# One core, conditioned attention: the transpose of z by VectorE 32x32 blocks and 16 transfers between partitions, from the ninth sequence on

## The edit

For sequences 8 to 31, VectorE turns each 32x32 block of z into a tile of its own right after its normalisation (`block_z`), 16 transfers of 32 partitions x 512 bytes (16 KB each) put the blocks in the partitions where they belong (`move_z`, issued by SyncE, the last thing in its step), and ScalarE and VectorE make the two parts from the moved tile in SBUF in the places of the program where they did from PSUM. The TensorE transposes of these sequences and TensorE's wait for the split ahead of `turn_probs(s, 0)` are gone. Sequences 0 to 7 are turned as before. The load of x waits for `z_blocked` in place of `z_turned`. Two constants now lie in tiles that are free at the start.

```diff
+        z_blocks = sb("z_blocks", [P, HPT, KT, HD])
+        z_turns = sb("z_turns", [P, HPT, KT, HD])
...
             def load_x(m):
-                if m >= GB:
+                if GB <= m < GB + ZD:
                     sp.wait_ge(z_turned, m - GB + 1)
+                elif m >= GB + ZD:
+                    sp.wait_ge(z_blocked, m - GB - ZD + 1)
                 sp.dma_start(z[:, m % GB, :], x[m]).then_inc(x_in[m % GB], 16)
...
+            def move_z(m):
+                sp.wait_ge(z_blocked, m - ZD + 1)
+                if m > ZD:
+                    sp.wait_ge(zT_done, m)
+                for a in range(GB):
+                    for c in range(HPT):
+                        sp.dma_start(z_turns[HD * c:HD * (c + 1), a, :, :].rearrange("p k n -> p (k n)"),
+                                     z_blocks[HD * a:HD * (a + 1), c, :, :].rearrange("p k n -> p (k n)")).then_inc(z_moved, 16)
...
                     store(s - 6)
+                if ZD <= s + 6 < SEQS:
+                    move_z(s + 6)
...
-                if within(s + 5):
+                if s + 5 < ZD:
                     pe.wait_ge(probsT_done, HPT * s) if s > 0 else pe.wait_ge(zT_done, GB + 1)
                     turn_z(s + 5, bank_t)
...
                 if within(s):
-                    if within(s + 5):
+                    if s + 5 < ZD:
                         pe.wait_ge(zT_done, s + 6)
                     else:
                         pe.wait_ge(probsT_done, HPT * s)
...
+            def keep_moved_z(m):
+
+                sc.wait_ge(k_done, GB * (m // GB - 1))
+                sc.wait_ge(v_done, GB * (m // GB - 1))
+                sc.wait_ge(z_moved, 256 * (m - ZD + 1))
+                at = slice((m % GB) * TOK, (m % GB + 1) * TOK)
+                act_fn(zT_hi[(m // GB) % 2][:, :, at].rearrange("p k (a n) -> p k a n", a=GB), z_turns[:, :, :, :].rearrange("p a k n -> p k a n"),
+                       ACT.Copy).then_inc(zhi_done, 1)
+
...
-                if within(s + 5):
+                if s + 5 < ZD:
                     keep_z(s + 5, bank_t)
+                elif within(s + 5):
+                    keep_moved_z(s + 5)
...
+            def block_z(m):
+                ve.wait_ge(z_done, m + 1)
+                if m > ZD:
+                    ve.wait_ge(z_moved, 256 * (m - ZD))
+                V.transpose(z_blocks[:, :, :, :].rearrange("p c k n -> p k c n"), z[:, m % GB, :].rearrange("p (k c n) -> p k c n", k=KT, c=HPT)).then_inc(z_blocked, 1)
+
+            def split_moved_z(m):
+                ve.wait_ge(zhi_done, m + 1)
+                at = slice((m % GB) * TOK, (m % GB + 1) * TOK)
+                par = (m // GB) % 2
+                V.tensor_tensor(zT_lo[par][:, :, at].rearrange("p k (a n) -> p k a n", a=GB), z_turns[:, :, :, :].rearrange("p a k n -> p k a n"),
+                                zT_hi[par][:, :, at].bitcast(F32).rearrange("p k (a n) -> p k a n", a=GB), ALU.subtract).then_inc(zT_done, 1)
+
...
-                if within(s + 5):
+                if s + 5 < ZD:
                     split_z(s + 5, bank_t)
+                elif within(s + 5):
+                    split_moved_z(s + 5)
...
                     normalise_z(s + 6)
+                if ZD <= s + 6 < SEQS:
+                    block_z(s + 6)
```

More of the change, by code:

```diff
@@ L68, in cond_attention @@
         ident_mod = sb("ident_mod", [P, HD])
-        rep_rows = sb("rep_rows", [P, P])
         minus_half = sb("minus_half", [P, GB])
@@ L72, in cond_attention @@
         C_NW, C_NB, C_QB, C_KB, C_SW, C_SB, C_EB, C_MASK = 0, 4, 8, 12, 16, 20, 24, 32
-        norm_b_rep = sb("norm_b_rep", [P, KT, HD])
         q_bias = sb("q_bias", [P, KT])
@@ L120, in cond_attention @@
         vec_rows = yT[0:64, 0:P]
+        norm_b_rep = yT[:, 3 * P:4 * P].rearrange("p (k j) -> p k j", j=HD)
+        rep_rows = probs[2][:, 0:P]
         cond_half = yT[:, P:P + ET * SEQS].rearrange("p (k s) -> p k s", s=SEQS)
@@ L125, in cond_attention @@
         bank_a, bank_b, bank_t, bank_y = pb("bank_a"), pb("bank_b"), pb("bank_t"), pb("bank_y")
+        ZD = 8
         z_banks = [bank_t, bank_y, score[2], score[3]]
@@ L144, in cond_attention @@
         stat1_done, aggr1_done, var1_done, rstd1_done, z_done = (sem(n) for n in ("stat1_done", "aggr1_done", "var1_done", "rstd1_done", "z_done"))
+        z_blocked, z_moved = sem("z_blocked"), sem("z_moved")
         z_turned, zhi_done, zT_done = sem("z_turned"), sem("zhi_done"), sem("zT_done")
```

## What the kernel has to compute

```python
xn = layer_norm(x, norm_w, norm_b)                      # z, with the weights folded into q_w, k_w, v_w
q = (xn @ q_w + q_b).reshape(B, T, H, -1)
k = (xn @ k_w + k_b).reshape(B, T, H, -1)
att = softmax(einsum('bnhl,bmhl->bnmh', q, k) + (1.0 - mask) * -1000000.0, axis=2)
v = ((xn @ v_w + v_b) * src_mask[:, :, None]).reshape(B, T, H, -1)
y = einsum('bnmh,bmhl->bnhl', att, v).reshape(B, T, D)
scale, shift = split(silu(emb) @ emb_w + emb_b, 2)
h = layer_norm(y, sb_norm_w, sb_norm_b) * (1.0 + scale) + shift
out = x + silu(h) @ out_w + out_b
```

## The kernel as it stood

| | |
|---|---|
| profiled execution, its own time | 590.55 us |
| span of the trace | 588.7 us |
| busy: TensorE / VectorE / ScalarE / GpSimd | 554.9 / 474.6 / 347.3 / 153.9 us |
| one step (300.92 to 317.59 us, with `moments_y`) | 16.67 us; TensorE busy 16.67, VectorE 14.71, ScalarE 10.45 |
| the next step (317.59 to 334.26 us, without) | 16.67 us; TensorE busy 16.67, VectorE 14.00, ScalarE 10.45 |
| granted TensorE clock, mean | 0.997 |
| chain of waits that ended last, by engine | TensorE 91%, VectorE 3%, ScalarE 3% |
| packets, data moved | 19867, 37.13 MB |

### Profiler output for the unedited kernel

The page is one execution under the profiler, slowest core; times in us unless marked ns, Lnnn a source line. Parts: engine busy times, 40 slices in busy tenths (PEclk is TensorE's granted clock), DMA queues, the critical chain, the costliest instruction groups (busy, mean ns, idle before and its releaser), DMA issues.

```text
span 588.7 us, 12223 instructions
## 1 busy us (share of the span) xinstructions
PE 554.9 (94%) x4579; PEld 438.2 (74%) x4579; DVE 474.6 (81%) x1048; ACT 347.3 (59%) x1301; POOL 153.9 (26%) x147
## 2 busy tenths in 40 slices
PE   2998989899999999999999999999999999998676
PEld 2676766678787887887888887888877887887454
DVE  5676788888888888988888888988888877888694
ACT  2716576666566656766565656765665656677521
POOL 1031101113333321333333222323333212312235
PEclk9999999999999999999999999999999999999999
DMA  8740321010110211121111211121111100011113
GB/s 245 270 157 19 134 75 62 19 37 19 55 55 20 73 55 55 45 65 55 55 34 41 72 55 56 37 72 55 38 37 55 37 24 33 19 55 37 54 37 107
DMA packets 19867, 37.13 MB, mean 63 GB/s; under 512 B 2049, under 2 KB 2113, under 8 KB 19809
## 3 DMA queue, kind: packets, MB, share of 16 engines
q1 hardware_dynamic: 19696, 36.31, 18.8%
q10 hardware_dynamic: 112, 0.03, 0.0%
HBM read 27.95 MB, written 8.39 MB: 62 GB/s over the span
## 4 chain that ended last, share of the span: by engine, by line
PE 91%; DVE 3%; ACT 3%; DMA 1%; POOL 1%; issue 1%; ACTq 0%
PE bank_b L245 30%; PE bank_a L245 29%; PE bank_t L311 10%; PE score L303 6%; PE bank_y L322 5%; PE bank_t L282 3%; PE bank_y L329 2%; PE bank_y L282 2%; DMA yT<-in_mask_BxS_ff_dram 1%; ACT probs L506 1%; PE bank_a L382 1%; PE bank_t L245 1%; POOL res L620 1%; POOL zT_lo L624 1%; PE bank_y L245 0%
## 5 line engine op out<-in xcount | busy, mean ns | idle before, releaser
L506 ACT ACTIVATE probs<-score,neg_max 128x128 f32<-128x128 f32 x512 | 180.0, 377 | 8.5 <-DVE neg_max L709 8.5
L506 ACT ACTIVATION_READ_ACCUMULATOR probs<-score,neg_max 128x1 f32 x512 | 111.6, 218 | 0.0
L607 POOL TENSOR_TENSOR rstd<-var,minus_half 128x1 f32<-128x1 f32 (+1 forms) x37 | 24.7, 667 | 260.6 <-DVE var L682 207.2
L709 DVE TENSOR_REDUCE neg_max<-score 128x4 f32<-128x512 f32 x128 | 88.5, 692 | 4.4
L706 DVE TENSOR_TENSOR score<-score,mask_row 128x512 f32<-128x512 f32 x128 | 88.5, 691 | 2.0 <-PE score L303 2.0
L311 PE MATMUL bank_t<-ident,probs 128*128 128x128 f32 x512 | 79.1, 277 | 8.7 <-ACT probs L506 6.6
L311 PEld LDWEIGHTS bank_t<-ident,probs 128*128 128x128 f32 x512 | 60.1, 140 | 28.4 <-DVE probsT L714 10.4
L612 POOL TENSOR_TENSOR v<-v,mask_tab 128x512 f32<-128x512 f32 x32 | 42.1, 1315 | 124.4 <-DVE v L698 124.4
L714 DVE COPY probsT<-bank_t 128x512 f32<-128x512 f32 x64 | 44.2, 690 | 28.7 <-PE bank_t L311 28.7
L524 ACT ACTIVATE hT_hi<-late 128x512 fp32r<-128x512 f32 x30 | 19.0, 632 | 76.2 <-DVE late L753 76.2
L512 ACT ACTIVATE probsT<-bank_t 128x512 f32<-128x512 f32 x64 | 37.9, 593 | 35.6 <-PE bank_t L311 35.6
(11 more groups left out here) (151 smaller groups left out, 1147.5 us busy)
## 6 DMA issues: line engine op xcount, KB each, us to landing
z<-in_x_dram SPq DMA_DIRECT2D x32, 256.0 KB, 2.7
res<-in_x_dram SPq DMA_DIRECT2D x32, 256.0 KB, 2.9
out_dram<-res SPq DMA_DIRECT2D x32, 256.0 KB, 2.0
late<-in_L_cond_emb_w_dram SPq DMA_DIRECT2D x2, 2048.0 KB, 7.7
mask_row<-in_mask_BxS_ff_dram SPq DMA_DIRECT2D x8, 256.0 KB, 3.8
y<-in_L_cond_q_w_dram SPq DMA_DIRECT2D x4, 256.0 KB, 7.9
v<-in_L_cond_k_w_dram SPq DMA_DIRECT2D x4, 256.0 KB, 6.9
late<-in_L_cond_v_w_dram SPq DMA_DIRECT2D x4, 256.0 KB, 7.5
```

Of the source, the lines that this page charges most:

```text
L506: last = act_fn(probs[h][:, cols], score[h][:, cols], ACT.Exp, bias=neg_max[:, s % 2, c:c + 1], accum_out=exp_sum[:, s % 2, c:c + 1])
L709: V.tensor_reduce(neg_max[:, s % 2, h * GB:(h + 1) * GB], score[h][:, :].rearrange("p (b n) -> p b n", b=GB), axis=AX_X, op=ALU.max, negat ...
```

## Expected

The transfer loop was to bound the kernel: 0.6 us block transpose, 5.1 us issue, 2.0 to 2.7 us landing, 0.1 us handovers and the engines' rest, middle 16.8 us against 16.67 us; some 4 us over 24 steps gave 595 us, range 578 to 612.

## Timing with the edit

Slower: a run takes 22.5% more time than it did.

The kernel after takes 724.02 us (median of 4 runs, 722.57 to 725.09) against 591.02 us before on the same chip: a ratio of 1.225, 95% interval 1.2214 to 1.2286. The span of the profiled execution is 722.2 us, 133.5 us longer than before.

The account below looks back on a forecast made before the run.

Parts of the forecast that it names:

- the direction: Whole kernel: predicted 595 us, with chances of 0.5 for slower, 0.35 for faster and 0.15 for the same.
- TensorE's gain: Between weighting and k projection: removing z's transpose and switches takes out 0.58 us, step 16.67 to 16.09 us at best.
- The loop as the new limit: Steps with moved z: block transpose, 16 transfers, ScalarE's copy and VectorE's work set the step, 16.8 us, not TensorE.
- block transpose, with its handover to SyncE: VectorE, behind z's normalisation: the new block transpose takes 0.6 us, near the normalisation's 0.55 us on the same shape.
- first start to last start, 15 distances: SyncE's queue: 16 transfers issued one after the other, the last starting 5.1 us after the first.
- landing of the last transfer: End of the 16 transfers: the last lands 2.0 to 2.7 us after its start, as stores and loads do.
- handovers: Between the engines of the loop: handovers add 0.1 us a step.
- ScalarE's copy to the end of VectorE's normalisation: Rest of the loop: 9.56 us in the kernel before, less 0.40 us idle; 0.7 us less in steps without moments.
- loop: Block transpose round to the next: 17.0 to 17.7 us with moments, 16.4 to 17.1 us on average, middle 16.8 us.
- the predicted loss: Each step, waiting on the transfers: about 0.15 to 0.2 us more, or some 4 us over 24 steps.
- small transfers start 0.34 us apart: SyncE's 16 issues: each transfer starts 0.34 us after the one before, as small loads did in the kernel before.
- TensorE's clock: Behind ScalarE's copy: time taken from the kernel before, where TensorE never rests; no term for a lower clock.

## Afterwards

### Why the direction held and the size did not

**The main cause.** The kernel is 22.5% slower because the 16 transfers of each sequence are issued one after the other, 0.63 us apart, and ScalarE's copy waits for the last of them. VectorE's block transpose, the issue, the landing, ScalarE's copy, VectorE's split and the rest of VectorE's step form a closed loop of 22.0 us, where TensorE set a step of 16.67 us before. With ScalarE's copy reading the blocks without waiting for the transfers, and all transfers still made, the kernel took 581.1 us (591.5 us before); with 8 transfers in place of 16, half of z left unmoved, it took 586.3 us.

**TensorE's gain: right in kind, too large.** The prediction took 0.58 us a step for the transpose of z with its switches. With the wait taken away the step fell from 16.67 to 16.25 us, by 0.42 us: the first four products of the k projection, which now follow the weighting at once, then took 1.13 us in place of 0.94 us, so 0.19 us of the 0.58 us did not go with the transposes.

**The loop as the new limit: right, but for TensorE's part in it.** The prediction said that block transpose, 16 issues, landing, ScalarE's copy and the rest of VectorE's step close a loop longer than TensorE's step. The chain of waits after the change runs through all of these, and also through TensorE, which the prediction did not list; the terms other than the issue came out within 0.85 us each. The mean of six steps against the terms of the sum (the middle of a range, the mean over steps with and without the moments):

| term, us a step | predicted | measured |
|---|---|---|
| block transpose, with its handover to SyncE | 0.6 | 0.74 |
| first start to last start, 15 distances | 5.1 | 9.84 |
| landing of the last transfer | 2.35 | 1.78 |
| handovers | 0.1 | 0.10 |
| ScalarE's copy to the end of VectorE's normalisation | 8.63 | 9.47 |
| loop | 16.8 | 21.93 |

(9.84 us is the mean length of 16 issues in those six steps, 10.43 us, less the last one's 0.59 us; 9.47 us is what remains.) By these terms the predicted loss was 0.13 us a step, some 3 us in all, where the prediction wrote 0.15 to 0.2 us and some 4 us; the slip changes nothing.

**The step that failed: "small transfers start 0.34 us apart".** The distance is 0.63 us, and in most steps a single issue of 1.0 to 1.9 us comes on top (16 issues take 10.0 to 11.3 us), so this term is 4.7 us too small, nearly all of the 5.1 us by which the loop was missed. The rows behind it were loads from DRAM on ScalarE's queue: most of 4 rows, and the one of 32 rows was the last, with no issue behind it to show its distance. Three runs looked at the difference. With 16 rows in a transfer in place of 32 an issue took 589 ns against 591: rows do not matter there. From ScalarE's queue it took 612 ns: the queue does not either. With DRAM as the source, 421 ns: the source does, for about 0.17 us. What makes the remaining 0.12 us between 0.46 and 0.34 us wasn't settled; loads of 32 rows from DRAM on ScalarE's queue, which would part the queue from the rows there, were not run. The trace before had a nearer row for that part: four loads of x at the start, issued by SyncE, took 1.88 us, 0.47 us each. They are 16 times as large, and the prediction did not use them.

The Trainium skill, in "DMA: Bandwidth & Descriptors", section "Issuing engines are not separate DMA queues", says that starting transfers from several engines saves only the sequencer's time to start them, "which is usually small relative to the DMA itself". For one of these transfers that time is 0.59 us against a landing 1.8 us after the start; 16 in a row make it the large part here, 9.84 us from the first start to the last against 1.78 us from there to the landing.

**The term that was left out: TensorE's clock.** The prediction took the time of the part of the loop behind ScalarE's copy from a kernel in which TensorE never rested. After the change TensorE waits in each step for a probability tile; behind a wait of 2.96 us its granted clock was 0.59 over 3.38 us, where it had been 1.00, and matmuls of 512 columns took 0.63 us in place of 0.39. Such products and the transposes among them stand in the loop: VectorE waits for what TensorE turns there. Filling the wait with 2.8 us of repeated products made the kernel 23.7 us faster (700.4 against 724.0 us), 1.0 us a step. The Trainium skill, in "TensorE: Matmul & The Clock Gate", section "HAM oscillation — how this bites in real kernels", describes a loop in which each wait for a transfer lets the clock fall, so that the next tile starts slowly every time. By that rule a step that waits for transfers loses more than the wait; the filled wait agrees with it.

**The range, and luck in the direction.** The range of 578 to 612 us allowed for 0.28 to some 0.39 us a transfer (an estimate: 612 us is a loop of about 17.6 us, 0.8 us above the middle, over 15 distances), that is for small deviations around a number read from the wrong kind of row. That the kernel became slower was luck as far as the sum goes: its middle lay 0.13 us above TensorE's step, with 0.7 us of spread in the landing alone, and the landing came out shorter than all of that spread. Less the 4.7 us, the measured loop would be 17.2 us, and some 16.2 us with the clock kept up as well (an estimate from the 1.0 us a step that the filled wait gave back): on either side of the 16.67 us before. The sum did not settle the direction; the size of the error did. A loop that just fails to fit hides nothing: each 0.1 us of distance adds 1.5 us to a step and 36 us to the kernel (15 distances, 24 steps).

### What to carry to other kernels

When work leaves the busiest engine for a path over transfers, add up the closed loop through all the engines that wait for one another, and compare its length with the step; a term that occurs 15 times a step has to be read from a row of the same kind: same source, same size, issued back to back. Here the number of transfers in the loop, and the wait for them, were what cost: 8 starts less, or a copy that did not wait, gave back all of the loss. The one leaves half of z unmoved and the other uses blocks in the wrong places, so they show the price and not the remedy; a copy that comes a step later, with the transfers in flight meanwhile, was not tried. And a wait on the way to TensorE can cost more than its length: here the work behind it ran at the lower clock and lay in the loop, which cost 1.0 us a step.

### What the runs showed of the hardware

A transfer of 32 rows of 512 bytes between partitions took 0.59 us to issue on SyncE's queue, and so did one of 16 rows; on ScalarE's queue one of 32 rows took 0.61 us. With DRAM as the source it took 0.42 us (medians, 16 in a row). One of the 16 in a row could take 1.0 to 1.9 us. The issue of one and the same load of x took 0.58 us right behind the transfers between partitions, 0.42 us right behind those from DRAM, and 0.33 us in the kernel before, where nothing stood just ahead of it: in these traces its length goes by what was issued before it. The median transfer between partitions landed 1.8 us after its start. VectorE's 32x32 block transpose of 128x512 f32 took 0.71 us, against 0.55 us for the normalisation of the same shape. The 384 transfers, when nothing waited for them, went beside a TensorE step of 16.25 us at clock 1.00.
